# The delta product of the scan, made half a chunk or more earlier

**Profiler page.** How to read it: one execution, slowest core, us unless ns; L and a number is a source line. 1 busy time by engine, 2 the same in 40 slices (tenths; PEclk the granted TensorE clock), 3 DMA queues, 4 the chain that set the end, 5 groups by cost and what they waited for, 6 DMA issues and landing times. The chain is left out here.

```text
span 1493.2 us, 42827 instructions
## 1 busy us (share of the span) xinstructions
PE 1253.8 (84%) x18024; PEld 941.2 (63%) x18024; DVE 976.2 (65%) x2162; ACT 753.7 (50%) x1455; POOL 490.8 (33%) x463
## 2 busy tenths in 40 slices
PE   2999767766795899779975899999999997799998
PEld 2888622222574677667745677777787776666665
DVE  1999678998797699757734454545455554266666
ACT  1676567774595687556663343444344342222222
POOL 2556435674113356434410222332322422000000
PEclk9999968889799699979987898999899998599999
DMA  7000000000000000000020000000000000000001
GB/s 230 17 16 16 2 11 0 1 0 1 0 1 1 26 19 17 2 2 2 2 57 1 2 3 4 4 3 4 3 3 3 4 3 3 12 17 16 23 17 39
DMA packets 21502, 21.95 MB, mean 15 GB/s; under 512 B 2960, under 2 KB 20032, under 8 KB 20928
## 3 DMA queue, kind: packets, MB, share of 16 engines
q1 hardware_dynamic: 19872, 18.65, 4.3%
q10 hardware_dynamic: 1440, 0.57, 0.1%
HBM read 16.53 MB, written 2.10 MB: 12 GB/s over the span
## 5 line engine op out<-in xcount | busy, mean ns | idle before, releaser
L1915 DVE TENSOR_TENSOR m_masked<-m_lower,all_pack_cst 128x1024 f32<-128x1024 f32 x64 | 78.1, 1220 | 99.6 <-PE m_lower L1702 99.6
L2081 PE MATMUL s_up<-s_xT,s_expert_weights 128*128 128x512 f32 x272 | 130.0, 601 | 0.0
L1829 POOL TENSOR_TENSOR m_q_factors<-all_pack_cst,m_c 128x512 f32<-128x512 f32 x16 | 16.8, 1049 | 312.3 <-DVE m_c L1892 312.3
L973 PE MATMUL b_y_bank<-b_states_c,all_pack_cst 128*128 128x512 f32 x128 | 79.4, 722 | 42.3 <-DVE b_states_c L927 40.9
L2054 ACT ACTIVATE s_gates<-s_up,s_expert_weights 128x512 f32<-128x512 f32 x68 | 46.7, 687 | 131.3 <-PE s_up L2081 131.3
L1794 ACT ACTIVATE m_inverse_T<-m_change 128x512 f32<-128x512 f32 x64 | 38.2, 597 | 121.7 <-PE m_change L1690 121.7
L733 POOL TENSOR_TENSOR b_inverse_u<-b_inverse,b_sqrt_delta_x 128x512 f32<-128x512 f32 x64 | 79.6, 1273 | 49.8 <-ACT b_inverse L802 49.3
L2108 PEld LDWEIGHTS s_down<-s_down_weights,s_gated 128*128 128x128 f32 x544 | 71.2, 191 | 33.1 <-issue 31.1
L2161 DVE SCALAR_TENSOR_TENSOR s_gated<-s_up,s_expert_weights,s_gates 128x512 f32<-128x512 f32 x68 | 51.0, 750 | 61.8 <-ACT s_gates L2054 61.7
L1639 PE MATMUL m_front<-m_hT,all_pack_w_e 128*128 128x128 f32 x512 | 88.9, 323 | 2.4 <-DVE m_q_products L1903 1.2
L1702 PE MATMUL m_lower<-m_inverse,m_k_products 32*128 32x64 f32 x2048 | 73.8, 279 | 10.8 <-ACT m_outT L1801 5.7
(11 more groups left out here) (434 smaller groups left out, 3324.2 us busy)
## 6 DMA issues: line engine op xcount, KB each, us to landing
s_expert_weights<-in_experts_dram SPq DMA_DIRECT2D x17, 193.5 KB, 2.4
all_pack_w_e<-in_w_e_dram SPq DMA_DIRECT2D x1, 2056.0 KB, 17.6
a_context<-in_ctxT_dram SPq DMA_DIRECT2D x16, 128.0 KB, 2.2
dc_context<-in_ctxT_dram SPq DMA_DIRECT2D x16, 128.0 KB, 2.2
all_pack_w_d<-in_w_d_dram SPq DMA_DIRECT2D x1, 1408.0 KB, 14.0
all_pack_w_c<-in_w_c_dram SPq DMA_DIRECT2D x1, 1026.0 KB, 10.1
turned_rows<-all_x_tiles SPq DMA_DIRECT2D x4, 256.0 KB, 3.0
all_residual_tiles<-turned_rows SPq DMA_DIRECT2D x4, 256.0 KB, 4.7
```

Source lines behind the costliest of these rows:

```text
L973: pe.matmul(yp[:, s // NSTATE % 2, :], k.c["ident"], hc[:, s % 4, :], start=False, stop=s % NSTATE == NSTATE - 1).then_inc(added, 1)
L1915: dve.tensor_tensor(Ym[:, :, :, :], Yp[:, :, 0:256].rearrange("p q (g n) -> p q g n", n=64), k.c[f"lvl{l}"].unsqueeze(1).unsqueeze(1).to_b ...
L2081: mm = pe.matmul(up[:, c % 2, h, :], w[p % 2]["fc1"][:, h * F1:(h + 1) * F1], xT[:, chunk(c)], start=True, stop=True)
```

**Timings so far.**

- device time, median of 3 (lowest to highest): 1492.69 us (1483.35 to 1495.61)
- the profiled execution's own time: 1495.0 us
- its span in the trace: 1493.2 us
- granted TensorE clock, mean of the span: 0.919
- busy share of the span: PE, DVE, ACT, POOL: 84%, 65%, 50%, 33%
- main loop of the scan stage, first scan to last product: 203.8 to 368 us
- PE, DVE, ACT, POOL busy in 203.8 to 244.6 us: 27.64, 33.36, 28.86, 24.17 us
- PE, DVE, ACT, POOL busy in 326.0 to 367.0 us: 29.90, 40.57, 19.97, 25.61 us

**Computes.**

```python
    def _L0_attn_ref(x, A_log, W_delta, b_delta, W_B, W_C, D_skip, norm_weight):
...
        rms = jnp.sqrt(jnp.mean(x * x, axis=-1, keepdims=True) + RMS_EPS)
        xn = norm_weight * x / rms
        delta = soft_clamp(jax.nn.softplus(xn @ W_delta + b_delta))
        Bp = xn @ W_B
        C = xn @ W_C
        A = -jnp.exp(A_log)
        half_dA = 0.5 * delta[..., None] * A
        denom_inv = 1.0 / jnp.maximum(1.0 - half_dA, STAB_EPS)
        A_bar = (1.0 + half_dA) * denom_inv
        B_bar = jnp.sqrt(delta)[..., None] * Bp[:, :, None, :] * denom_inv
        Bx = B_bar * xn[..., None]

        def step(h, inp):
            a_t, bx_t, c_t = inp
            h = a_t * h + bx_t
            y_t = jnp.einsum('bdn,bn->bd', h, c_t)
            return (h, y_t)
```

**Patch.** In TensorE's program of the scan stage, `rate(1)` (the delta product of the second chunk) is issued in the prefix, behind `skip(0)` and ahead of the wait for the moved B and C terms. The products of the third and fourth chunks are issued behind state 9 of the chunk two in front, in place of state 1 of the chunk just in front. Their number, shapes, data and the bank are the same; no other engine's program is changed.

```diff
@@ -992,6 +992,7 @@
             mm.then_inc(bc_done, 1)
             pe.wait_ge(made, 4)
             skip(0)
+            rate(1)
             pe.wait_ge(first_moved, 16 * 3)
             spread_b(0)
             spread_b(1)
@@ -1003,8 +1004,8 @@
                         add(at)
                 if s < NS - 2:
                     spread_b(s + 2)
-                if n == 1 and c < NC - 1:
-                    rate(c + 1)
+                if n == 9 and c < NC - 2:
+                    rate(c + 2)
                 if n == 6 and c:
                     turn_out(c - 1)
                 if n == 13 and c < NC - 1:
```

**Estimate beforehand.** The prediction took VectorE to set the scan stage's pace; savings of 3.8, 3.0 and 1.1 us, together about 8, took 1492.7 to 1484.7 us, forecast as 1485 us in a range of 1477 to 1491.

**After the run.** The kernel now needs 0.61% less time.

With the change the kernel takes 1481.34 us (median of 22 executions, 1469.61 to 1491.52), the kernel before, timed on the same chips, 1486.84 us (22 executions, 1480.77 to 1500.22). The ratio on record is 0.9939, with a 95% interval of 0.9920 to 0.9959: 0.61% of 1486.84 us is 9.1 us, between 6.1 and 11.9 us. The two medians themselves lie 5.5 us apart and the two means 8.1 us (1488.84 and 1480.72 us), so the size of the gain is known from the times only roughly. The profiled execution took 1479.52 us, and its span is 1477.7 us, against 1495.0 and 1493.2 us before.

A forecast was written before the change was run, and what follows sets the result against it.

The forecast's parts named there:

- The main cause: Scan stage, first three chunks: ScalarE's 3.90, 3.04 and 1.14 us waits for TensorE's delta product precede VectorE's long idle times.
- That VectorE sets the pace: Scan stage: VectorE is busy nearly throughout the last chunk, with one long idle time in each of the three before.
- That the first product fits the prefix for nothing: Prefix: the 1.91 us product fits into the 4.19 us in which TensorE waits for the moved terms.
- The sum of the long idle times: First three chunks: VectorE's idle time shrinks by the smaller of wait and idle time, 3.8, 3.0 and 1.1, about 8 us.
- That ScalarE's order of work keeps the rest idle: Second and third long idle times: about 1.0 and 1.6 us remain, from the order of ScalarE's own work.
- That the moved products cost under 1 us at the tenth state: Tenth state: moved products may hold a C row back by under 1 us, partly hidden; nothing counted for it.
- The slower outcome of 1497 us: Tenth state: 1.91 us product delays VectorE twice, gaps come from ScalarE's order, later clock lower; about 1497 us.
- The term that was missing: Scan loop: the forecast counted only the three long idle times of VectorE and had no term for shorter ones.
- That the gain is passed on whole: Barrier behind the scan stage: passes the gain of about 8 us on whole, as later stages do the same work.

**Why the prediction was right.**

The forecast was 1485 us, 8 us less than the 1492.69 us it started from, a median of three; measured were 1481.34 us and, by the ratio, a gain of 9.1 us (6.1 to 11.9 us). That the time itself came within 4 us is partly luck: over 22 executions the kernel before took 1486.84 us, 5.9 us less than the start.

**The main cause.** ScalarE used to stand still at the second pair of states of each chunk for the delta product of the next one, 3.90, 3.04 and 1.14 us. The factors it makes next, GpSimd's product with them and VectorE's B product then came late one after the other, and VectorE sets the pace of the scan loop. With the wait gone, and the idle times that followed from it, the loop went from 161.7 to 150.0 us. Two kernels tell the wait from the load. In both the product is early and TensorE does four extra C-row matmuls, together of about its size, at its old place; in one of them ScalarE also waits there as it used to. That one's loop took 159.6 us, the other's 151.1 us, and their times were 1488.82 and 1480.80 us, 8.0 us apart.

**That VectorE sets the pace** was right: of the 161.7 us of the loop before it worked 145.4 us, and of the 150.0 us after 145.2 us, where the next busiest engine, TensorE before and ScalarE after, worked 113.0 and 110.0 us. All of the loop's gain was VectorE's idle time: 15.6 us became 3.8 us.

**That the first product fits the prefix for nothing** was right: it took 1.02 us there, and TensorE still waited 3.33 us for the moved terms behind it.

**The sum of the long idle times**, each smaller by the lesser of itself and ScalarE's wait (3.8 + 3.0 + 1.1, about 8 us), was right as a sum: 10.55 us became 2.54 us, 8.0 us less. Term by term it was rougher. The first fell by 3.0 us and not 3.8, since VectorE came to it sooner, the 0.77 us wait for a C row ahead of it being gone too; these two together fell from 4.59 to 0.80 us, by 3.8 us. The second vanished, where 1.0 us was to remain; in the second trace of the same kernel before it was 2.68 us, and with the first product alone moved 2.69 us, so its 4.04 us had about 1.4 us of that one execution in it. The third fell by 0.95 us, from 2.69 to 1.74 us, where 1.1 us was forecast.

**That ScalarE's order of work keeps the rest idle**, 1.0 us in the second chunk and 1.6 us in the third, did not hold as forecast: 1.74 us were left in the third chunk and none in the second. Before each of these chunks ScalarE copies the C row of the sixteenth state, and how late that row came went with what was left. The two copies in the kernel after, the first ahead of the second chunk and the second ahead of the third:

```profile
238.76 0.60 ACT L815 ACTIVATE b_c_copy<-b_c_bank 128x512 f32<-128x512 f32 x1 [2.17 <-PE b_c_bank L958]
...
278.41 0.60 ACT L815 ACTIVATE b_c_copy<-b_c_bank 128x512 f32<-128x512 f32 x1 [4.69 <-PE b_c_bank L958]
```

In the four traces with both later products moved and no wait of ScalarE for them (the whole change, the same with four extra C-row matmuls, and the two later products alone, twice) there are eight such places. At four of them ScalarE waited 4.52 to 5.70 us for the C row, and VectorE's idle time behind it was 1.74 to 1.76 us; at the other four it waited 2.17 to 2.66 us, and VectorE stood idle 0.15 us at most. From the copy to the first step of `soften` it is 4.35 us in both, so a late copy makes the work behind it late. TensorE was slower ahead of the late row: its two skip matmuls there took 1.91 us in place of 1.02 us in the kernel after.

**That the moved products cost under 1 us at the tenth state** was right: 0.22 us of idle time in the first chunk behind the product at 227.12 us, which the profile puts down to no engine, and none in the second. The slower outcome of 1497 us, in which a late C row would hold VectorE up twice, did not come. With four extra C-row matmuls at the old place of the product the loop was 1.1 us longer, no more than two traces of one kernel differ by (0.8 and 2.4 us).

**The term that was missing** is the short idle times, for which nothing was counted. They were 5.05 us and became 1.26 us. Of the 3.8 us that went, 1.65 us stood at the thirteenth state of the first chunk and 0.41 us at the ninth, and both stand behind slow matmuls of TensorE; 0.77 us is the C row behind the product; the rest, shorter ones, was not followed. Behind ScalarE's wait VectorE stood idle until 216.66 us, and TensorE, with one small matmul from 214.61 to 219.84 us, had nothing to add up. TensorE's timeline of the kernel before shows what followed:

```profile
217.04 0.39 PE L958 MATMUL b_c_bank<-b_bc_terms,all_pick 96*128 96x512 bf16 x1 [2.44 <-ACT b_c_copy L815]
219.84 2.07 PE L973 MATMUL b_y_bank<-b_states_c,all_pack_cst 128*128 128x512 f32 x2 [2.40 <-DVE b_states_c L927]
221.70 0.63 PE L958 MATMUL b_b_bank<-b_bc_terms,all_pick 96*128 96x512 bf16 x1
222.13 0.63 PE L958 MATMUL b_c_bank<-b_bc_terms,all_pick 96*128 96x512 bf16 x1
222.56 3.62 PE L973 MATMUL b_y_bank<-b_states_c,all_pack_cst 128*128 128x512 f32 x4
225.97 0.51 PE L958 MATMUL b_b_bank<-b_bc_terms,all_pick 96*128 96x512 bf16 x1
226.32 0.38 PE L958 MATMUL b_c_bank<-b_bc_terms,all_pick 96*128 96x512 bf16 x1
```

and that of the kernel after, at the same states (it begins with the adding up that stood at 219.84 us before):

```profile
215.41 1.12 PE L973 MATMUL b_y_bank<-b_states_c,all_pack_cst 128*128 128x512 f32 x2 [2.41 <-DVE b_states_c L927]
216.37 0.38 PE L958 MATMUL b_b_bank<-b_bc_terms,all_pick 96*128 96x512 bf16 x1
216.59 0.38 PE L958 MATMUL b_c_bank<-b_bc_terms,all_pick 96*128 96x512 bf16 x1
216.80 2.03 PE L973 MATMUL b_y_bank<-b_states_c,all_pack_cst 128*128 128x512 f32 x4
218.68 0.38 PE L958 MATMUL b_b_bank<-b_bc_terms,all_pick 96*128 96x512 bf16 x1
218.90 0.38 PE L958 MATMUL b_c_bank<-b_bc_terms,all_pick 96*128 96x512 bf16 x1
```

The same four matmuls take 3.62 us and then 2.03 us. In both traces the two matmuls ahead of them, at 219.84 and 215.41 us, begin 2.45 us behind VectorE's scan of the fifth state (217.39 and 212.96 us); from there to the last row, the C row of the eighth state, it is 6.48 us before and 3.49 us after. The granted clock in the 4 us ahead of those two matmuls and in the 4 us from their start on, before and then after (columns: window, its length, busy time of PE, PEld, DVE, ACT and POOL with instructions, granted clock, share and rate of DMA):

```profile
215.84:219.84 4.00, 0.39 (x2) 0.10 (x2) 3.15 (x5) 3.92 (x6) 4.00 (x4) 0.95 0.00 0
219.84:223.84 4.00, 4.00 (x6) 1.81 (x7) 4.00 (x6) 1.95 (x3) 4.00 (x4) 0.50 0.00 0
```

```profile
211.41:215.41 4.00, 1.59 (x7) 0.40 (x5) 3.17 (x6) 3.92 (x6) 4.00 (x4) 1.00 0.00 0
215.41:219.41 4.00, 3.86 (x10) 1.36 (x10) 4.00 (x6) 2.05 (x4) 4.00 (x4) 1.00 0.00 0
```

Before, TensorE was busy 0.39 us of the 4 and was then granted half its clock, the 1.2 GHz level; after, it was busy 1.59 us and kept 2.4 GHz. The Trainium skill, "TensorE: Matmul & The Clock Gate", section "Part 1: The HAM clock gate (the "warmup" mystery)", says that throttled is the default and that activity lifts it; these two traces agree, 0.50 behind 0.39 us of work and 1.00 behind 1.59 us. But the busy time just ahead does not decide it alone, and the clock also falls where ScalarE has not waited: with the first product alone moved, TensorE was busy 1.96 us of the 4 us ahead of the same matmuls and was then granted 0.58, and in the kernel after the clock is 0.60 in 224 to 228 us.

What the slow clock costs can be followed row by row. ScalarE copies the C row of the eighth state 9.35 us behind the scan of the fifth state before (226.74 - 217.39) and 6.35 us after (219.31 - 212.96). From that copy to the second pair of factors behind it, that of the thirteenth state, it is 7.65 us in both (to 234.39 and 226.96 us). VectorE waits 1.65 us for them before; after, they are there before it comes, and it does not wait. In eight traces the time of those four matmuls and this idle time go together. The idle times are those listed, of 0.15 us or more. "Load" stands for four extra C-row matmuls at the place that the product left, "wait" for ScalarE's wait put back there; the first product is that of the second chunk:

| kernel | four matmuls, us | idle time at the 13th state, us |
|---|---|---|
| before | 3.62 | 1.65 |
| before, once more | 3.30 | 1.65 |
| two later products alone, second trace | 3.60 | 1.64 |
| two later products alone, first trace | 2.53 | 0.99 |
| same load, and the wait | 2.49 | 0.94 |
| first product alone | 2.19 | 0.65 |
| same load | 2.03 | 0.23 |
| whole change | 2.03 | none |

The first five have ScalarE's wait in the first chunk; the three without it have 0.65 us at most. So the way from the slow clock to the second idle time is read from the rows. That the stall is what lowers the clock is argued from this order and the windows; no kernel held the clock and kept the wait.

**That the gain is passed on whole** holds as far as the traces can be read. The second layer's memory stage begins with these matmuls, before and then after (shortest, median and longest in ns, first and last start in us):

```profile
L1702 PE MATMUL m_lower<-m_inverse,m_k_products x2048: 227/270/471, 838.2 to 1266.8; 32*128 32x64 f32 x187
```

```profile
L1703 PE MATMUL m_lower<-m_inverse,m_k_products x2048: 228/270/471, 826.5 to 1253.6; 32*128 32x64 f32 x187
```

They start 11.7 us earlier, by all that the loop became shorter; in eight traces this start less the length of the loop is 675.8 to 678.3 us. Behind it the stages scatter: outside the loop as a whole the same work took 1320.6 to 1331.5 us. The 11.7 us of the loop lie within the interval of 6.1 to 11.9 us, at its edge.

So the mechanism was right in the main, the wait and its way to VectorE. What was mis-sized is the term for the short idle times: nothing, where 3.8 us went; and the idle time left over was put down to ScalarE's order of work alone, where each time a late C row stood ahead of it.

**What to carry to other kernels.**

A small product that another engine waits for is best issued as soon as its input and its bank are free: here 1 to 2 us of TensorE's work held up ScalarE, GpSimd and VectorE one behind the other, and at its new place at most 0.22 us of VectorE's idle time stood behind it. Follow such a wait to the engine that sets the pace, and count its idle time there, the short ones too, since each stall delays work that the next one waits for. When a gain is under 1% of a long kernel, measure the stage it acts in, and trace it twice: the loop before took 161.7 and 160.9 us in two traces, that with the two later products alone moved 155.3 and 157.7 us, while the rest of the kernel scattered by 11 us.

**What the hardware showed that was not expected.**

A stall of one engine was followed a few microseconds later by a lower granted clock of TensorE, in the middle of a stage: behind 4 us with 0.39 us of work it was 0.50, and two matmuls of 128x512 f32 took 2.07 us in place of 1.12 us. The level it has at one place changes from one execution of the same code to the next: one delta product took 1.87 us in one trace of the kernel before and 1.02 us in another. The same work outside the loop took 1320.6 to 1331.5 us in eight traces; most of the difference is in the memory stage of the second layer, from the first to the last start of its `m_lower` matmuls 438.9 us in the kernel before and 431.4 us in the second trace of the two later products alone. Why that stage scatters was not tried.
